# A language-model tower on Trainium2: the second half's first keys made per row tile, residual powers taken last, half of a weight prepared later

## Chip, cores and metric

The kernel runs on all 8 cores of one Trainium2 chip, one sequence of 512 tokens on each core, with no exchange between cores. The metric is the device time in microseconds (us) of the slowest core, as the median of several executions.

## What is computed

Each core looks up 512 token rows of 192 channels, normalises them, runs a bidirectional weighted recurrence over the tokens (attention in the RWKV manner), a gated channel mix and a feed-forward layer. Cut to what matters here:

```python
h = one_hot(ids) @ table                       # (512, 192)
x = layernorm(h)
# attention block
g = ln(x, ln1_w, ln1_b)
k, v, sr = g @ Wk_a.T, g @ Wv_a.T, sigmoid(g @ Wr_a.T)
y = bi_wkv(decay / T, first / T, k, v)         # forward and backward scans with running maxima
x = x + sr * y @ Wo_a.T
g = ln(x, ln2_w, ln2_b)
x = x + sigmoid(g @ Wr_f.T) * (square(relu(g @ Wk_f.T)) @ Wv_f.T)
h = h + x
# feed-forward block
h = h + gelu(layernorm(h) @ in_w.T + in_b) @ out_w
```

## The kernel before

The order of the work is written out by hand: each engine (TensorE is PE in the profile, VectorE is DVE, ScalarE ACT, GpSimd POOL, SyncE SP) has its own program, and semaphores tie them together. Nothing is scheduled by a planner. The names below are those of the kernel.

**Tokens.** The 512 tokens are four row tiles of 128, two of them a half (`half(0)`, `half(1)`). SP issues the weight loads; POOL issues four indirect DMAs that gather the rows into `h0`, and the later weight loads of SP (`raw_kf` first, L249) wait for the last gather. DVE takes mean and variance of each tile (L543, L548) and writes two arguments per tile into `var_arg` (L555 and L556): entry 0 for the residual's layernorm, entry 1 for the two layernorms in a row that feed the attention. POOL raises both to the power of minus one half in one instruction per event (`first_inv_sqrt`, L269), in three events: tiles 0 and 1 together, tile 2, tile 3. DVE then writes `normed` (L570), PE transposes it (`turn_tokens`, L900 and L901: channels 0 to 127 into `turned_a`, the last 128 into `turned_b`), and ACT or DVE applies the affine part while moving it to SBUF: `x_a` (128 channels), `x_b` (64 channels in order in the lower partitions, the same reversed in time in the upper ones). Half 0 lies in PSUM banks 0 and 1, half 1 in banks 6 and 7, so the copies of half 1 wait until both its tiles are transposed (`x_turned` 4).

**Keys.** `keys_a_tall` (L908, contraction over 128 rows) and `keys_a_low` (L918, over 64 rows) fill `key_a`, a half (256 columns) at a time, and DVE scans its running maximum behind each half (`first_maxima_f`, L633). Each float32 matmul stands in the trace as two MATMUL rows. After it PE makes the values (`projection_a`, `projection_b`), the keys of the remaining 64 channels in both directions (`keys_s`), values and receptance (L928, L931), one `keep_warm` and the swap (L1129).

**Recurrence.** Three slots, F (forward), G (backward) and S (the last 64 channels, both directions stacked): DVE makes maxima, distances, scans of denominators and numerators, ACT the exponentials, POOL products, PE the sums (L960). `first_residual` (L576) writes the first two tiles of the residual, `last_shift` (L581) the shift of the others; PE and ACT read them only near 33 us.

**Split weights.** The channel-mix weight `kf_w`, `rf_w` and `in_w` are each split into a high and a low part: ACT copies the raw weight rounded (`high_part`, L370), POOL subtracts it from the raw one (`low_part`, L287). Part 0 holds channels 0 to 127, part 1 the other 64. Both parts of `kf_w` are made before the recurrence; `first_chunks` and `chunks` on PE use them behind it, part 1 last in each product. POOL's `square` makes the squares of the channel mix, `second_residual` adds the rows again.

The few lines that fix the order on PE before the change:

```python
turn_tokens(2)
pe.wait_ge(qkv_in, 16)
keys_a_tall(0)
turn_tokens(3)
keys_a_low(0)
keys_a_tall(1)
keys_a_low(1)
projection_a(value_a, VA)
```

Of the kernel before, what the change touches and what calls it, by code (L numbers as in the profile page):

```python
# [10 lines left out]
ALU = mybir.AluOpType  # L11
# [3 lines left out]
P = 128  # L15
EPS = 1e-5
# [8 lines left out]
def tower(nc, ids_in_dram, table, vecs_in_dram, ident_in_dram, w_qkv, w_qkv_b, w_wo, w_kf, w_rf, w_vf, w_in, w_out, w_ln2, out):  # L25
# [10 lines left out]

    LN = ["mix0", "mix1", "ffn0", "ffn1"]
    SLOTS = ["F", "G", "S"]
    TOKENS = ["tiles01", "tile2", "tile3"]
# [21 lines left out]
    def nth(order, event):  # L61
        return order.index(event) + 1

    with ExitStack() as ctx:
# [62 lines left out]
        still = sb("still", [P, T], F32R)  # L127

        ps = ctx.enter_context(nc.psum_tensor("ps", [P, 8, T], F32))
        turned_a, turned_b = (ps[:, 0], ps[:, 6]), (ps[:, 1], ps[:, 7])  # L130
        key_a = ps[:].rearrange("p b t -> p (b t)")[:, 2 * T + HT:3 * T + HT]
        key_s, value_a, value_rec_b, rec_a, swap_bank = (ps[:, n] for n in (7, 4, 5, 6, 7))
        dist_f = ps[:, 6]
# [128 lines left out]
        def _(pool):  # L262
            g = nc.gpsimd

            def first_inv_sqrt(event):

                h, cols = ((0, slice(0, 2)), (1, slice(0, 1)), (1, slice(1, 2)))[TOKENS.index(event)]
                pool.wait_ge(var_ready, nth(VARIANCES, event))
                g.tensor_tensor(rstd[:, h, :, cols], var_arg[:, h, :, cols], minus_half[:, :, cols], ALU.pow)\  # L269
                    .then_inc(rstd_ready, 1)  # L270

            def inv_sqrt(event):

# [52 lines left out]
            first_inv_sqrt("tiles01")  # L326
            first_inv_sqrt("tile2")
            first_inv_sqrt("tile3")
            low_part(kf_w, raw_kf, kf_high, kf_low, 0)
            low_part(kf_w, raw_kf, kf_high, kf_low, 1)  # L330
            weigh_values(0)
            backward_argument()
            weigh_values(1)
# [7 lines left out]
            low_part(rf_w, raw_rf, rf_high, rf_low, 0)  # L341
            low_part(rf_w, raw_rf, rf_high, rf_low, 1)
            inv_sqrt("mix0")
            pool.wait_ge(normed_ready, nth(LN, "mix0"))
            low_part(in_w, raw_in, in_high, in_low, 0)
            inv_sqrt("mix1")
            square(0)
            low_part(in_w, raw_in, in_high, in_low, 1)
            square(1)
            second_residual()  # L350
# [8 lines left out]
        def _(act):  # L359
# [106 lines left out]
            affine(x_a[:, half(0)], turned_a[0][:, half(0)], slice(0, P), LN1_W).then_inc(xa_ready, 1)  # L466
            affine(x_b[low, half(0)], turned_b[0][up, half(0)], up, LN1_W + 1).then_inc(xb_ready, 1)
            affine(x_b[up, half_rev(0)], turned_b[0][up, half(0)], up, LN1_W + 1).then_inc(xr_ready, 1)
            act.wait_ge(x_turned, 4)
            affine(x_a[:, half(1)], turned_a[1][:, half(1)], slice(0, P), LN1_W).then_inc(xa_ready, 1)  # L470
            act.wait_ge(x1_ready, 1)
            affine(x_b[up, half_rev(1)], turned_b[1][up, half(1)], up, LN1_W + 1).then_inc(xr_ready, 1)
            for part in range(2):
                act.wait_ge(kf_in[part], 16)
                high_part(kf_w, raw_kf, kf_high, part)
            decay_factors(0)
            decay_factors(1)
            weights("F")
# [50 lines left out]
        def _(dve):  # L529
# [19 lines left out]

            def first_variances(h, cols, last):  # L550


                dve.wait_ge(dve_step, last)
                var = mean_var[:, 0, 2 * h + cols.start:2 * h + cols.stop, 1]
                v.tensor_scalar(var_arg[:, h, 0, cols], var, EPS, None, ALU.add)  # L555
                v.tensor_scalar(var_arg[:, h, 1, cols], var, 1.0 + EPS, EPS * EPS, ALU.mult, ALU.add)\  # L556
                    .then_inc(var_ready, 1)

            def variances(event, last):

# [11 lines left out]

            def first_residual(j):

                dve.wait_ge(rstd_ready, nth(TOKENS, ("tiles01", "tiles01", "tile2", "tile3")[j]))
# [3 lines left out]
            def last_shift():  # L579

                v.scalar_tensor_tensor(shift[:], mean_var[:, 0, 2:4, 0], -1.0, rstd[:, 1, 0, :], ALU.mult, ALU.mult)\  # L581
                    .then_inc(shift_ready, 1)

# [42 lines left out]

            def first_maxima_f(h):

                dve.wait_ge(key_filled, h + 1)
# [204 lines left out]
            dve.wait_ge(x_turned, 4)  # L834
# [55 lines left out]
        def _(pe):  # L890
# [5 lines left out]
            def turn_tokens(j):  # L896

                pe.wait_ge(x_normed, j + 1)
                c = slice(j * P, (j + 1) * P)
                nc.tensor.transpose(turned_a[j // 2][:, c], normed[:, j, 0:P], eye)  # L900
                nc.tensor.transpose(turned_b[j // 2][:, c], normed[:, j, C - P:C], eye)\  # L901
                    .then_inc(x_turned, 1)

            def keys_a_tall(h):

                c = half(h)
                pe.wait_ge(xa_ready, h + 1)
                mm(key_a[:, c], qkv_w[:, KA:KA + P], x_a[:, c], start=True, stop=False)  # L908

            def keys_a_low(h):  # L910

                c = half(h)
                pe.wait_ge(qkv_b_in, 16)
                if h:
                    pe.wait_ge(x1_ready, 1)
# [106 lines left out]
            def first_chunks():  # L1022

                events, c = ("kf0.0", "kf0.1", "kf0.2"), half(0)

                def part(m, n, act, **flags):
                    return mm(ring_bank(events[m])[:, 0:HT], kf_w[:, n, m * P:(m + 1) * P], act, **flags)  # L1027

                pe.wait_ge(high_ready, 1)
                for m in range(3):  # L1030
                    free_ring(events[m])
                    part(m, 0, act_a[:, 0, c], start=True, stop=False)
                    part(m, 1, act_a[:, 0, c], start=False, stop=False)
# [3 lines left out]
                pe.wait_ge(low_ready, 2)  # L1037
                for m in range(3):
                    part(m, 2, act_b[:, c], start=False, stop=False)
                    part(m, 3, act_b[:, c], start=False, stop=True).then_inc(ring_filled, 1)  # L1040
# [78 lines left out]
            pe.wait_ge(xr_ready, 2)  # L1119
# [128 lines left out]
```

## Time and profile before

| what | us |
|---|---|
| median of 3 runs | 77.32 |
| lowest and highest of them | 76.85 and 77.47 |
| the profiled execution, its own time | 76.87 |
| its span, first to last instruction, slowest core | 75.0 |
| spans of the eight cores | 74.6 to 75.0 |
| TensorE's granted clock | full (0.999 to 1.0) on every core |

The profile is of one execution on the slowest core. PE is a matmul, PEld a weight load, which runs beside matmuls. A row of the timeline gives start and duration; of several instructions of one line together ("x2") the duration is that of the whole run. The number in brackets is how long the engine had been idle, and for what. L-numbers are lines of the kernel before; in the changed kernel the same instructions stand up to 13 lines further down.

### The profile page before, as it was taken

What the parts mean: (1) busy time and instruction counts of PE and PEld (TensorE: products, weight loads), DVE (VectorE), ACT (ScalarE), POOL (GpSimd) and SP (SyncE); (2) the same over time, 40 slices, a digit from 0 to 9 for tenths busy, and PEclk for the clock granted to TensorE, in tenths of its full rate; (3) what the DMA queues carried; (4) which work ended last, traced back from release to release, by engine and by line L of the source; (5) the groups of instructions that cost most, each with busy time, mean ns of one, the idle gap of its engine ahead of it and who ended that gap; (6) DMA issues with size and microseconds to landing.
All of it is one profiled execution on the core that took longest, in us unless ns stands there. A gap on an engine that the chain in (4) does not pass through costs nothing.

```text
span 75.0 us, 1131 instructions; the slowest of 8 cores (74.6 to 75.0 us)
## 1 busy us (share of the span) xinstructions
PE 67.6 (90%) x365; PEld 54.2 (72%) x365; DVE 50.8 (68%) x147; ACT 41.9 (56%) x82; POOL 38.4 (51%) x43
## 2 busy tenths in 40 slices
PE   0299999999998699999989999999999999999960
PEld 0277884444442446779669999999979989999950
DVE  3530696789999998978987642445539635999720
ACT  6001008839999999999667796400840873680000
POOL 1088774078899999641395969940300259000000
PEclk9999999999999999999999999999999999999999
DMA  0385008989994000000000000000000000100021
GB/s 1 32 164 188 15 14 234 247 174 325 305 303 191 5 0 0 0 0 0 9 0 0 4 0 0 9 0 0 0 0 0 0 4 0 52 0 9 21 84 52
DMA packets 2582, 4.58 MB, mean 61 GB/s; under 512 B 634, under 2 KB 1608, under 8 KB 2576
## 3 DMA queue, kind: packets, MB, share of 16 engines
q1 hardware_dynamic: 2384, 4.40, 21.8%
q0 software_dynamic: 192, 0.10, 0.6%
q8 instruction: 3, 0.05, 0.3%
q14 instruction: 3, 0.02, 0.1%
HBM read 4.40 MB, written 0.39 MB: 64 GB/s over the span
## 4 chain that ended last, share of the span: by engine, by line
PE 55%; DMA 13%; ACT 8%; POOL 8%; issue 6%; DVE 5%; SPq 0%; POOLq 0%; DVEq 0%
PE ps L1060 13%; PE ps L960 9%; DMA raw_kf<-in_w_kf 8%; PE ps L954 3%; PE ps L951 3%; PE ps L957 3%; PE ps L952 3%; PE ps L956 3%; DMA h<-in_table,rows 3%; POOL h L321 3%; PE ps L1089 3%; PE ps L1027 3%; DMA ids<-in_ids 2%; PE ps L943 2%; POOL st_den L303 2%
## 5 line engine op out<-in xcount | busy, mean ns | idle before, releaser
L977 PE MATMUL ps<-still 128*128 128x512 f32 x27 | 10.2, 526 | 3.4 <-DVE still L801 3.4
L977 PEld LDWEIGHTS ps<-still 128*128 128x128 f32 x27 | 6.6, 256 | 5.0 <-DVE still L801 3.4
L276 POOL TENSOR_TENSOR ln_rstd<-ln_arg,minus_half 128x2 f32<-128x2 f32 x4 | 2.9, 727 | 12.2 <-DVE ln_arg L564 12.2
L457 ACT ACTIVATE hid<-ps,vecs 128x256 f32<-128x256 f32 x12 | 5.7, 476 | 4.7 <-PE ps L957 3.5
L1060 PE MATMUL ps<-vf_w,hid 128*128 128x192 f32 x48 | 8.3, 326 | 0.0
L1060 PEld LDWEIGHTS ps<-vf_w,hid 128*128 128x128 f32 x48 | 7.7, 190 | 0.0
L321 POOL DMA_INDIRECT h<-in_table,rows x4 | 4.2, 1058 | 3.8 <-issue 3.8
L315 POOL TENSOR_TENSOR hid<-hid 128x256 f32<-128x256 f32 x9 | 5.3, 615 | 0.6 <-ACT hid L455 0.6
L287 POOL TENSOR_TENSOR kf_w<-raw_kf,kf_w 128x768 fp32r<-128x768 f32 x2 | 3.6, 1816 | 3.5 <-ACT kf_w L370 3.5
L455 ACT ACTIVATE hid<-ps 128x256 f32<-128x256 f32 x12 | 4.3, 381 | 1.5 <-PE ps L957 1.0
L1060 PE MATMUL ps<-out_w,hid 128*128 128x192 f32 x24 | 4.2, 326 | 0.0
L287 POOL TENSOR_TENSOR in_w<-raw_in,in_w 128x768 fp32r<-128x768 f32 x2 | 3.7, 1842 | 0.6 <-DVE normed L598 0.6
L1060 PEld LDWEIGHTS ps<-out_w,hid 128*128 128x128 f32 x24 | 3.9, 190 | 0.0
L654 DVE TENSOR_TENSOR_SCAN st_num<-ps,ev 128x511 f32<-128x511 f32 x3 | 3.6, 1202 | 0.3 <-POOL ev L298 0.3
L785 DVE TENSOR_TENSOR hid_split<-hid,hid_split 128x128 fp32r<-128x128 f32 x12 | 3.5, 292 | 0.4
L543 DVE BATCH_NORM_STATS2 stats<-h 128x6 f32<-128x192 f32 x4 | 1.3, 356 | 3.5 <-DMA h<-in_table,rows 3.5
L654 DVE TENSOR_TENSOR_SCAN st_den<-ps,new_in 128x511 f32<-128x511 f32 x3 | 3.6, 1212 | 0.0
L951 PE MATMUL ps<-act_a,in_w 128*128 128x256 f32 x12 | 3.6, 303 | 0.0
L450 ACT ACTIVATE gate<-ps 128x384 f32<-128x384 f32 x2 | 1.0, 491 | 4.7 <-PE ps L1052 4.6
L745 DVE TENSOR_TENSOR hid<-hid,ps 128x256 f32<-128x256 f32 x3 | 1.3, 421 | 3.3 <-ACT hid L455 3.3
L1089 PE MATMUL ps<-out_split,hid_split 128*128 128x384 f32 x12 | 3.5, 355 | 0.0
L954 PE MATMUL ps<-act_a,in_w 128*128 128x256 f32 x12 | 3.4, 282 | 0.0
(185 smaller groups left out, 207.7 us busy)
## 6 DMA issues: line engine op xcount, KB each, us to landing
raw_kf<-in_w_kf SPq DMA_DIRECT2D x2, 384.0 KB, 4.7
raw_in<-in_w_in SPq DMA_DIRECT2D x1, 768.0 KB, 9.0
vf_w<-in_w_vf SPq DMA_DIRECT2D x1, 576.0 KB, 10.5
out_w<-in_w_out SPq DMA_DIRECT2D x1, 576.0 KB, 12.4
qkv_w<-in_w_qkv SPq DMA_DIRECT2D x1, 416.0 KB
out<-resid SPq DMA_DIRECT2D x4, 96.0 KB, 1.6
wo_w<-in_w_wo SPq DMA_DIRECT2D x1, 288.0 KB, 6.8
raw_rf<-in_w_rf SPq DMA_DIRECT2D x1, 192.0 KB, 6.5
```

The lines of the kernel that those rows point to most:

```text
L287: g.tensor_tensor(dst[:, 2 * part + 1, :], raw[:, part, :], dst[:, 2 * part, :].bitcast(F32), ALU.subtract).then_inc(low, 1)
L315: g.tensor_tensor(x, x, x, ALU.mult).then_inc(pool_squared, 1)
L321: g.indirect_dma_start(out=h0[:, j, :], out_offset=None, in_=table, in_offset=bass.IndirectOffsetOnAxis(ap=rows[:, j:j + 1], axis=0), boun ...
L455: a.activation(hid[:, m, half(h)], bank[:, 0:HT], ACT.Relu).then_inc(relu_ready, 1)
L457: a.activation(hid[:, m, half(h)], bank[:, 0:HT], ACT.Gelu, bias=vecs[:, B_IN + m:B_IN + m + 1])\
L654: v.tensor_tensor_scan(state[:, s, write][:, o], keep_bank[s][:, read][:, o], new[:, s, read][:, o], 0.0, ALU.mult, ALU.add).then_inc(st_r ...
L951: mm(o, w[:, 0, cols], act_a[:, 0, c], start=True, stop=False)
L954: mm(o, w[:, 0, cols], act_a[:, 1, c], start=False, stop=False)
L960: ins = mm(bank, lhs, rhs, start=first, stop=done is not None)
L977: mm(bank, still[:, 0:P], still[:], start=True, stop=True)
L1060: ins = mm(o, hid[:, m, j * P:(j + 1) * P], w[:, m, :], start=(m == 0), stop=(m == NH - 1))
L1089: ins = mm(bank, high, out_split[:, m, :, :], start=(m == 0), stop=(m == NH - 1))
```

## The change

1. **Powers.** `first_variances` writes only the attention's argument; a new `residual_variances` writes the residual's argument of all four tiles at once. POOL's three events become smaller (2, 1 and 1 elements in place of 4, 2 and 2), and a fourth event, "residuals", with 4 elements follows them. `first_residual` and `last_shift` wait for it and move on DVE from before the copy of `x_b` to between the two first scans.
2. **Keys of half 1 per row tile.** Tile 2 is transposed into banks 6 and 4, tile 3 into banks 7 and 5. The copies to `x_a` and `x_b`, and the two key matmuls, are made per tile, of 128 columns. ACT moves the reversed copy of half 0 behind those of tiles 2 and 3, and PE waits for both reversed copies (`xr_ready` 2) before `projection_a` in place of before `projection_b`, since the values are written into bank 4.
3. **Half of the channel-mix weight.** ACT's rounded copy of part 1 of `kf_w` moves from before the decay factors to behind the last table load, ahead of `normalise_odd(0)`. POOL's subtraction moves to where the first part of `in_w` was split, and that one moves behind `square(0)`. PE waits for part 0 at the start of `first_chunks`, and for part 1 before its part 1 products.

The diff, cut to its core:

```diff
-        turned_a, turned_b = (ps[:, 0], ps[:, 6]), (ps[:, 1], ps[:, 7])
+        turned_a = [ps[:, n, j * P:(j + 1) * P] for j, n in enumerate((0, 0, 6, 7))]
+        turned_b = [ps[:, n, m * P:(m + 1) * P] for m, n in ((0, 1), (1, 1), (2, 4), (2, 5))]
...
             first_inv_sqrt("tile3")
+            first_inv_sqrt("residuals")
             low_part(kf_w, raw_kf, kf_high, kf_low, 0)
-            low_part(kf_w, raw_kf, kf_high, kf_low, 1)
...
             inv_sqrt("mix0")
-            pool.wait_ge(normed_ready, nth(LN, "mix0"))
-            low_part(in_w, raw_in, in_high, in_low, 0)
+            low_part(kf_w, raw_kf, kf_high, kf_low, 1)
             inv_sqrt("mix1")
             square(0)
+            low_part(in_w, raw_in, in_high, in_low, 0)
             low_part(in_w, raw_in, in_high, in_low, 1)
...
-            act.wait_ge(x_turned, 4)
-            affine(x_a[:, half(1)], turned_a[1][:, half(1)], slice(0, P), LN1_W).then_inc(xa_ready, 1)
-            act.wait_ge(x1_ready, 1)
-            affine(x_b[up, half_rev(1)], turned_b[1][up, half(1)], up, LN1_W + 1).then_inc(xr_ready, 1)
-            for part in range(2):
-                act.wait_ge(kf_in[part], 16)
-                high_part(kf_w, raw_kf, kf_high, part)
+            for j in (2, 3):
+                act.wait_ge(x_turned, j + 1)
+                affine(x_a[:, j * P:(j + 1) * P], turned_a[j], slice(0, P), LN1_W).then_inc(xa_ready, 1)
+            affine(x_b[up, half_rev(0)], ps[up, 1, half(0)], up, LN1_W + 1).then_inc(xr_ready, 1)
+            act.wait_ge(x1_ready, 2)
+            affine(x_b[up, half_rev(1)].rearrange("p (j t) -> p j t", j=2), ps[up, 4:6, 2 * P:3 * P],
+                   up, LN1_W + 1).then_inc(xr_ready, 1)
+            act.wait_ge(kf_in[0], 16)
+            high_part(kf_w, raw_kf, kf_high, 0)
...
             a.preload_act_table_set("gelu_and_others")
+            act.wait_ge(kf_in[1], 16)
+            high_part(kf_w, raw_kf, kf_high, 1)
             normalise_odd(0)
...
             var = mean_var[:, 0, 2 * h + cols.start:2 * h + cols.stop, 1]
-            v.tensor_scalar(var_arg[:, h, 0, cols], var, EPS, None, ALU.add)
...
+            def residual_variances():
+                var = mean_var[:, 0, :, 1].rearrange("p (h j) -> p h j", h=2)
+                v.tensor_scalar(var_arg[:, :, 0, :], var, EPS, None, ALU.add).then_inc(var_ready, 1)
...
             normalise_token(2)
+            residual_variances()
             normalise_token(3)
-            last_shift()
-            first_residual(0)
-            first_residual(1)
...
-            affine(x_b[low, half(1)], turned_b[1][up, half(1)], up, LN1_W + 1).then_inc(x1_ready, 1)
+            for j in (2, 3):
+                dve.wait_ge(x_turned, j + 1)
+                affine(x_b[low, j * P:(j + 1) * P], turned_b[j][up, :], up, LN1_W + 1).then_inc(x1_ready, 1)
             first_maxima_f(0)
+            first_residual(0)
+            first_residual(1)
+            last_shift()
             first_maxima_f(1)
...
             keys_a_tall(1)
             keys_a_low(1)
+            keys_a_tall(2)
+            keys_a_low(2)
+            pe.wait_ge(xr_ready, 2)
             projection_a(value_a, VA)
...
-            pe.wait_ge(kf_low, 2)
+            pe.wait_ge(kf_low, 1)
             first_chunks()
```

How the instructions stand. PE from the first key matmul to the first values, before:

```order
L908 MATMUL ps<-x_a,qkv_w 128x256
L900 MATMUL ps<-ident,normed 128x128
L901 MATMUL ps<-ident,normed 128x128
L918 MATMUL ps<-x_b,qkv_b 128x256
L908 MATMUL ps<-x_a,qkv_w 128x256
L918 MATMUL ps<-x_b,qkv_b 128x256
L928 MATMUL ps<-x_a,qkv_w 128x512
L931 MATMUL ps<-x_b,qkv_b 128x512
```

and after the change:

```order
L918 MATMUL ps<-x_a,qkv_w 128x256
L910 MATMUL ps<-ident,normed 128x128
L911 MATMUL ps<-ident,normed 128x128
L928 MATMUL ps<-x_b,qkv_b 128x256
L918 MATMUL ps<-x_a,qkv_w 128x128
L928 MATMUL ps<-x_b,qkv_b 128x128
L918 MATMUL ps<-x_a,qkv_w 128x128
L928 MATMUL ps<-x_b,qkv_b 128x128
L938 MATMUL ps<-x_a,qkv_w 128x512
L941 MATMUL ps<-x_b,qkv_b 128x512
```

L908 and L918 (now L918 and L928) are the tall and the low key matmul, L928 (now L938) the first value projection. One pair of 256 columns has become two pairs of 128.

DVE from the normalisation of tiles 2 and 3 to the second scan, before:

```order
L570 TENSOR_SCALAR normed<-h,mean_var,rstd 128x192 x2
L581 SCALAR_TENSOR_TENSOR shift<-mean_var,rstd 128x2
L576 TENSOR_SCALAR resid<-h,mean_var,rstd 128x192 x2
L612 TENSOR_SCALAR x_b<-ps,vecs 64x256
L633 SCALAR_TENSOR_TENSOR mx<-wu,ps 128x256
L633 SCALAR_TENSOR_TENSOR mx<-wu,mx,ps 128x256
```

and after the change:

```order
L578 TENSOR_SCALAR normed<-h,mean_var,rstd 128x192
L565 TENSOR_SCALAR var_arg<-mean_var 128x2x2
L578 TENSOR_SCALAR normed<-h,mean_var,rstd 128x192
L621 TENSOR_SCALAR x_b<-ps,vecs 64x128 x2
L642 SCALAR_TENSOR_TENSOR mx<-wu,ps 128x256
L584 TENSOR_SCALAR resid<-h,mean_var,rstd 128x192 x2
L590 SCALAR_TENSOR_TENSOR shift<-mean_var,rstd 128x2
L642 SCALAR_TENSOR_TENSOR mx<-wu,mx,ps 128x256
```

`x_b` is now copied by two instructions, `var_arg` of the residuals has come in ahead of the last `normed`, and `resid` and `shift` stand between the two scans (`mx`).

POOL from the second split weight to the end of the squares, before:

```order
L287 TENSOR_TENSOR rf_w<-raw_rf,rf_w 128x192 x2
L276 TENSOR_TENSOR ln_rstd<-ln_arg,minus_half 128x2
L287 TENSOR_TENSOR in_w<-raw_in,in_w 128x768
L276 TENSOR_TENSOR ln_rstd<-ln_arg,minus_half 128x2
L315 TENSOR_TENSOR hid<-hid 128x256 x6
L287 TENSOR_TENSOR in_w<-raw_in,in_w 128x768
L315 TENSOR_TENSOR hid<-hid 128x256 x3
```

and after the change:

```order
L289 TENSOR_TENSOR rf_w<-raw_rf,rf_w 128x192 x2
L278 TENSOR_TENSOR ln_rstd<-ln_arg,minus_half 128x2
L289 TENSOR_TENSOR kf_w<-raw_kf,kf_w 128x768
L278 TENSOR_TENSOR ln_rstd<-ln_arg,minus_half 128x2
L317 TENSOR_TENSOR hid<-hid 128x256 x6
L289 TENSOR_TENSOR in_w<-raw_in,in_w 128x768 x2
L317 TENSOR_TENSOR hid<-hid 128x256 x3
```

The second part of `kf_w` stands where the first of `in_w` stood, and both parts of `in_w` now stand between the two groups of squares (`hid`).

## Rows read from the trace of the kernel before

**Rows 1.** One stretch: its length, busy us of PE, PEld, DVE, ACT, POOL, clock

```profile
15.60:24.70 9.10, 8.97 (x21) 3.79 (x21) 8.92 (x11) 8.52 (x17) 8.69 (x7) 1.00 0.85 266
```

**Rows 2.** Chain that ended last: start us, us, engine and line

```profile
9.36 1.05 POOL rstd L269
...
11.62 0.15 DVE var_arg L555
...
11.92 0.77 POOL rstd L269
...
24.85 8.15 PE ps L960 x28
```

**Rows 3.** Timeline before the first scans: start us, us, engine [idle before]

```profile
10.35 0.81 SPq L249 DMA_DIRECT2D raw_kf<-in_w_kf  x2
...
11.02 0.35 DVE L543 BATCH_NORM_STATS2 stats<-h 128x6 f32<-128x192 f32 x1
...
11.70 0.14 DVE L556 TENSOR_SCALAR var_arg<-mean_var 128x1 f32<-128x1 f32 x1
...
12.71 0.38 DVE L570 TENSOR_SCALAR normed<-h,mean_var,rstd 128x192 f32<-128x192 f32 x1 [0.59 <-POOL rstd L269]
...
13.08 0.66 DVE L576 TENSOR_SCALAR resid<-h,mean_var,rstd 128x192 f32<-128x192 f32 x2
...
13.78 0.55 DVE L612 TENSOR_SCALAR x_b<-ps,vecs 64x256 f32<-64x256 f32 x1
...
14.36 0.69 DVE L633 TENSOR_TENSOR_SCAN mx<-wu,ps 128x256 f32<-128x256 f32 x1
...
15.60 0.75 DVE L633 TENSOR_TENSOR_SCAN mx<-wu,mx,ps 128x256 f32<-128x256 f32 x1 [0.56 <-PE ps L918]
```

**Rows 4.** Groups by form, line 269 on POOL: busy us, mean ns

```profile
L269 POOL TENSOR_TENSOR rstd<-var_arg,minus_half 128x2 f32<-128x2 f32 x2 | 1.5, 756 | 0.8 <-DVE var_arg L556 0.8
...
L269 POOL TENSOR_TENSOR rstd<-var_arg,minus_half 128x4 f32<-128x4 f32 x1 | 1.0, 1042 | 0.6 <-DVE var_arg L556 0.6
```

**Rows 5.** Timeline of PE: transposes, keys, values, the swap

```profile
12.46 0.60 PE L908 MATMUL ps<-x_a,qkv_w 128*128 128x256 f32 x2
...
13.15 0.33 PE L900 MATMUL ps<-ident,normed 128*128 128x128 f32 x1
...
13.52 0.70 PE L918 MATMUL ps<-x_b,qkv_b 64*128 64x256 f32 x2
...
14.87 0.70 PE L918 MATMUL ps<-x_b,qkv_b 64*128 64x256 f32 x2
...
15.49 1.12 PE L928 MATMUL ps<-x_a,qkv_w 128*128 128x512 f32 x2
...
16.46 1.02 PE L931 MATMUL ps<-x_b,qkv_b 128*128 128x512 f32 x2
...
23.55 1.02 PE L1129 MATMUL ps<-dist_s,ident 128*128 128x512 f32 x2
```

**Rows 6.** Timeline of ACT before the decay factors

```profile
14.36 0.56 ACT L378 ACTIVATE x_b<-ps,vecs 64x256 f32<-64x256 f32 x1 [0.17 <-DVE x_b L612]
...
16.35 0.84 ACT L370 ACTIVATE kf_w<-raw_kf 128x768 fp32r<-128x768 f32 x1 [0.56 <-DMA raw_kf<-in_w_kf]
...
17.21 0.60 ACT L404 ACTIVATE new_in<-ps 128x512 f32<-128x512 f32 x1
```

**Rows 7.** Timeline of ACT, POOL and PEld from 37 us on

```profile
37.05 0.46 ACT L385 ACTIVATE normed<-normed,ln_rstd 128x192 f32<-128x192 f32 x1 [0.92 <-DVE normed L589]
...
37.45 1.84 POOL L287 TENSOR_TENSOR in_w<-raw_in,in_w 128x768 fp32r<-128x768 f32 x1 [0.64 <-DVE normed L598]
...
39.77 0.78 PEld L1027 LDWEIGHTS ps<-act_b,kf_w 128*128 128x128 f32 x6
...
46.86 1.75 POOL L315 TENSOR_TENSOR hid<-hid 128x256 f32<-128x256 f32 x3
...
53.33 0.71 POOL L276 TENSOR_TENSOR ln_rstd<-ln_arg,minus_half 128x2 f32<-128x2 f32 x1 [3.77 <-DVE ln_arg L564]
```

More of the change, by code:

```diff
@@ L38, in tower @@
     SLOTS = ["F", "G", "S"]
-    TOKENS = ["tiles01", "tile2", "tile3"]
+    TOKENS = ["tiles01", "tile2", "tile3", "residuals"]
     VARIANCES = TOKENS + LN
@@ L265, in first_inv_sqrt @@
             def first_inv_sqrt(event):
-                h, cols = ((0, slice(0, 2)), (1, slice(0, 1)), (1, slice(1, 2)))[TOKENS.index(event)]
+                h, k, cols = ((0, 1, slice(0, 2)), (1, 1, slice(0, 1)), (1, 1, slice(1, 2)),
+                              (slice(0, 2), 0, slice(0, 2)))[TOKENS.index(event)]
+                power = minus_half[:] if event == "residuals" else minus_half[:, 0, cols]
                 pool.wait_ge(var_ready, nth(VARIANCES, event))
-                g.tensor_tensor(rstd[:, h, :, cols], var_arg[:, h, :, cols], minus_half[:, :, cols], ALU.pow)\
-                    .then_inc(rstd_ready, 1)
+                g.tensor_tensor(rstd[:, h, k, cols], var_arg[:, h, k, cols], power, ALU.pow).then_inc(rstd_ready, 1)
             def inv_sqrt(event):
@@ L465, in _ @@
             act.wait_ge(x_turned, 2)
-            affine(x_a[:, half(0)], turned_a[0][:, half(0)], slice(0, P), LN1_W).then_inc(xa_ready, 1)
-            affine(x_b[low, half(0)], turned_b[0][up, half(0)], up, LN1_W + 1).then_inc(xb_ready, 1)
-            affine(x_b[up, half_rev(0)], turned_b[0][up, half(0)], up, LN1_W + 1).then_inc(xr_ready, 1)
-            act.wait_ge(x_turned, 4)
-            affine(x_a[:, half(1)], turned_a[1][:, half(1)], slice(0, P), LN1_W).then_inc(xa_ready, 1)
-            act.wait_ge(x1_ready, 1)
-            affine(x_b[up, half_rev(1)], turned_b[1][up, half(1)], up, LN1_W + 1).then_inc(xr_ready, 1)
-            for part in range(2):
-                act.wait_ge(kf_in[part], 16)
-                high_part(kf_w, raw_kf, kf_high, part)
+            affine(x_a[:, half(0)], ps[:, 0, half(0)], slice(0, P), LN1_W).then_inc(xa_ready, 1)
+            affine(x_b[low, half(0)], ps[up, 1, half(0)], up, LN1_W + 1).then_inc(xb_ready, 1)
+            for j in (2, 3):
[7 more added lines that the diff above has]
+            high_part(kf_w, raw_kf, kf_high, 0)
             decay_factors(0)
@@ L573, in first_residual @@
             def first_residual(j):
-                dve.wait_ge(rstd_ready, nth(TOKENS, ("tiles01", "tiles01", "tile2", "tile3")[j]))
+                dve.wait_ge(rstd_ready, nth(TOKENS, "residuals"))
                 v.tensor_scalar(resid[:, j, :], h0[:, j, :], mean_var[:, 0, j, 0:1], rstd[:, j // 2, 0, j % 2:j % 2 + 1],
@@ L579, in last_shift @@
             def last_shift():
+                dve.wait_ge(rstd_ready, nth(TOKENS, "residuals"))
                 v.scalar_tensor_tensor(shift[:], mean_var[:, 0, 2:4, 0], -1.0, rstd[:, 1, 0, :], ALU.mult, ALU.mult)\
@@ L627, in first_maxima_f @@
             def first_maxima_f(h):
-                dve.wait_ge(key_filled, h + 1)
+                dve.wait_ge(key_filled, 2 * h + 1)
                 if h:
@@ L833, in _ @@
             low, up = slice(0, CB), slice(CB, P)
-            dve.wait_ge(x_turned, 4)
-            affine(x_b[low, half(1)], turned_b[1][up, half(1)], up, LN1_W + 1).then_inc(x1_ready, 1)
+            for j in (2, 3):
+                dve.wait_ge(x_turned, j + 1)
+                affine(x_b[low, j * P:(j + 1) * P], turned_b[j][up, :], up, LN1_W + 1).then_inc(x1_ready, 1)
             first_maxima_f(0)
+            first_residual(0)
+            first_residual(1)
+            last_shift()
             first_maxima_f(1)
@@ L898, in turn_tokens, with keys_a_tall, keys_a_low @@
                 pe.wait_ge(x_normed, j + 1)
-                c = slice(j * P, (j + 1) * P)
-                nc.tensor.transpose(turned_a[j // 2][:, c], normed[:, j, 0:P], eye)
-                nc.tensor.transpose(turned_b[j // 2][:, c], normed[:, j, C - P:C], eye)\
+                nc.tensor.transpose(turned_a[j], normed[:, j, 0:P], eye)
+                nc.tensor.transpose(turned_b[j], normed[:, j, C - P:C], eye)\
                     .then_inc(x_turned, 1)
-            def keys_a_tall(h):
-                c = half(h)
-                pe.wait_ge(xa_ready, h + 1)
+            def keys_a_tall(n):
+                c = (half(0), slice(2 * P, 3 * P), slice(3 * P, 4 * P))[n]
+                pe.wait_ge(xa_ready, n + 1)
                 mm(key_a[:, c], qkv_w[:, KA:KA + P], x_a[:, c], start=True, stop=False)
-            def keys_a_low(h):
-                c = half(h)
+            def keys_a_low(n):
+                c = (half(0), slice(2 * P, 3 * P), slice(3 * P, 4 * P))[n]
                 pe.wait_ge(qkv_b_in, 16)
-                if h:
-                    pe.wait_ge(x1_ready, 1)
+                if n:
+                    pe.wait_ge(x1_ready, n)
                 else:
@@ L1037, in first_chunks @@
                 pe.wait_ge(low_ready, 2)
+                pe.wait_ge(kf_low, 2)
                 for m in range(3):
@@ L1116, in _ @@
             keys_a_low(1)
+            keys_a_tall(2)
+            keys_a_low(2)
+            pe.wait_ge(xr_ready, 2)
             projection_a(value_a, VA)
             pe.wait_ge(pad_ready, 1)
-            pe.wait_ge(xr_ready, 2)
             projection_b(value_a, VA, value_filled)
```

## Prediction

> **What bounds the kernel now.** I read the table of windows first, then the chain that ended last, then the timelines of the engines before and after the recurrence. From 15.6 to 24.7 us three engines are nearly full at once: of 9.10 us PE is busy 8.97, DVE 8.92, POOL 8.69, ACT 8.52, and the clock is full [rows 1]. Every one of them starts on the second scan of the first keys, so the whole recurrence moves with the start of that scan, at 15.60, for which DVE had waited 0.56 us on PE's low key matmul [rows 3]. Behind it the chain runs on DVE to 24.85 and then on PE [rows 2]; PE has little room meanwhile, since from 15.49 on it works without a hole and ends the swap at 23.55 + 1.02 = 24.57, 0.28 before the next piece of the chain. No DMA is on that stretch: the reader is to see that a gain there is a gain at the end, if nothing later has a fixed time. The loads that later stages need were issued from 10.35 on and don't depend on the recurrence; nothing in the chain after 24.85 waits for one.
>
> So there are three questions: how much sooner does the second scan start, does PE's row of projections start as much sooner, and does the work that was moved behind the recurrence find room.
>
> **Powers.** The chain goes through POOL's power of tiles 0 and 1 (9.36, 1.05 us), and again through that of tile 3 (11.92, 0.77 us) [rows 2]. With 4 elements it takes 1.042 us, with 2 it takes 0.756 [rows 4], so 0.143 per element, and a single one by that line 0.61. I have no row of one element; the ends are 0.76 (no cheaper than two) and 0.38 (half of two); 0.61 lies on the line and nearest to the row of two. DVE's second argument (L556 at 11.70) started 0.08 behind the first (L555 at 11.62), and with one instruction per event that 0.08 goes too [rows 2, 3]. The first event is 0.08 + 0.29 = 0.37 us shorter. The statistics of tile 3 started at 11.02, directly behind the two normalisations that waited for that power, and SP, which waits for the last gather, had already issued at 10.35 [rows 3]; so the gather isn't late and the statistics start at about 10.65. From there to the power of tile 3 it was 0.90 us and is now 0.82, the power ends 0.16 sooner, and the last `normed` starts at 12.71 - 0.37 - 0.08 - 0.15 = 12.11 in place of 12.71 [rows 3]. PE's last transpose goes from 13.15 to 12.55 [rows 5]. The tall key matmul of half 0 ahead of it moves by only the 0.37, from 12.46 to 12.09; its two passes keep PE until about 12.5 (its 0.60 includes the drain of the last pass), so it just lets the transpose through. Term: 0.60 us sooner, and between 0.45 and 0.64 with the ends of the power.
>
> The new argument for the residuals (DVE) falls in DVE's wait of 0.59 us for POOL, and costs nothing [rows 3]. The new power of 4 elements lies on POOL behind tile 3, from about 12.1 to 13.1. POOL has nothing else to do then, and its first reader on DVE comes at 14.4. Without that cover of 1.3 us DVE would stall between the scans.
>
> **Keys on PE.** From the last transpose to the low key matmul of half 0: 13.15 to 13.52, 0.37. A pair of passes over 256 columns took 14.87 to 15.49, 0.62 us; one over 512 columns took 15.49 to 16.46, 0.97 us [rows 5]. That line gives 0.27 fixed and 0.35 per 256 columns, so 0.44 for 128. The trace has no float32 pair of 128 columns between these two shapes of weights. The ends are 0.31 (half of 0.62, nothing fixed) and 0.62 (nothing saved). I take 0.44. Then, after the change: low 0 at 12.92, tall of tile 2 at 13.54, low 13.98, tall of tile 3 at 14.42, low 14.86, values 15.30. With a pair of P us the last low matmul starts at 13.54 + 3P. From its start to the scan it was 15.60 - 14.87 = 0.73, of which 0.62 - P goes. So the scan can start at 13.65 + 4P: 15.41 for P = 0.44. It breaks even with 15.60 at P = 0.49. The copies are ready long before: the copies of tile 3 can start 0.4 to 0.5 behind the last transpose, near 13.0, as 64 x 256 took DVE 0.55 and ACT 0.56 [rows 3, 6], even undiminished pieces end by 13.6, and they are wanted at 14.42 and 14.86.
>
> The Trainium skill ("TensorE: Matmul & The Clock Gate", Back-to-back issue gap) says that in a stream of weight loads and matmuls the spacing is set by both, and gives about 81 ns at 128 columns against 131 ns at 512. By a straight line between these two, 256 columns would cost 98 ns, and halving them would save only 17%: an estimated P of 0.51, with the scan at 15.7 and no gain left. This trace shows a steeper fall, 0.97 to 0.62 from 512 to 256 [rows 5], and has nothing at 128.
>
> **DVE between the scans.** The first scan stands behind the low matmul of half 0: before 13.52 to 14.36, now 12.92 + 0.84 = 13.76 at the latest. It takes 0.69, the two residuals 0.66 [rows 3], the shift some 0.1 (a tiny operation like L556, 0.14 [rows 3]): DVE is free for the second scan at 15.2. PE's 15.41 is later, so the residuals hide, with 0.2 to spare. Were PE faster, DVE would set the scan at 15.2.
>
> **PE's row of projections.** It started at 15.49 and starts at 15.30, 0.19 sooner, the same as the scan. The new wait ahead of `projection_a` is for ACT's two reversed copies. ACT takes the copies of tile 2 and 3, the last from 13.0, then two of 0.56 [rows 6]: it is done at about 14.7 to 14.8. Margin 0.5 us. What is queued behind that wait is everything PE does, so beyond the margin the whole recurrence would be late.
>
> **ACT and POOL in the recurrence.** ACT waited 0.56 us for the second part of `raw_kf`, copied it from 16.35 to 17.19, and took the first distance at 17.21 [rows 6]. Had that copy stayed, ACT would have had no gain at all: this part of the change removes no time of its own, it lets the gain of the others through. POOL loses a subtraction of some 1.8 us there, in the stretch where it was 8.69 of 9.10 busy, and starts its first product with ACT's factor.
>
> **Behind the recurrence.** ACT's copy (0.84) goes into the 0.92 us that ACT idled ahead of `normalise_odd(0)` at 37.05 [rows 6, 7]: it fits with 0.08 left. POOL's subtraction (1.84) then starts with the old one of `in_w`, at about 37.1, and ends near 38.9; PE wants part 1 from 39.77 [rows 7]. Margin 0.8. On POOL 1.84 us more now stand ahead of the last squares, 46.86 to 48.6 before, to 50.4 after; the residual addition follows them until 51.5, and the next power is at 53.33 [rows 7]. POOL idled 3.77 us ahead of it, so this costs nothing. If the cover at ACT were gone, the price is up to 0.84 us on the path.
>
> **The sum.** Against the profiled execution, whose own time is 76.87 us (span 75.0): second scan 0.19 sooner, PE's row 0.19 sooner, the rest at nothing: 76.7. That execution lies 0.45 under the median of the three runs, 77.32. The mean of those three and it is 77.13, which less 0.19 is 76.9. I give 76.8, between the two.
>
> **Rivals.**
> 1. Each half pair costs about half (P 0.31 to 0.38), and DVE becomes the bound at 15.2. For it: P is a line through two points, and the 0.60 of L908 at 12.46 looks shorter than the 0.70 of the others [rows 5]. Gain 0.4: 76.5.
> 2. The time is only in part in the columns. P is 0.49 to 0.53, the upper one halfway between my 0.44 and the 0.62 of nothing saved, and the shorter powers are eaten by two more pairs: scan between 15.6 and 15.8, 0 to 0.2 later, 77.0. For it: the fixed part of 0.27 is more than half of my P. The Trainium skill's spacing rule named above comes to this.
> 3. Slower: the four small pairs cost as much as large ones. P is 0.62, the scan starts at 13.65 + 2.48 = 16.13 and the values at 16.0, 0.5 later than before. It decides against the change from P = 0.49 on. For it: both L918 pairs take the same 0.70 with a wait ahead of them. Against it: 512 to 256 columns did save 0.35. Then 77.4.
> 4. The gain arrives at 37 us and the copy on ACT doesn't fit: a copy 0.2 longer or a later table load takes back all. Scan at 15.4, but the odd transposes unmoved: 77.1. Against it: the copies took 0.84 each time.
> 5. The change doesn't do what it says: the last transpose stays at 13.15, because something other than the power releases it (the gather, or the key matmul in front). Then P = 0.44 makes the scan 0.4 later and the result 77.5. Against it: SP at 10.35 [rows 3].
>
> **Chances.** Forecast 45% (own range 76.5 to 77.1), rival 1 20%, rival 2 17%, rival 3 9%, rival 4 5%, rival 5 4%. The runs before differ by 0.6 us, which is about what a measurement of this kernel can't tell from no change (1%, 0.77 us). To be faster by over 1% takes rival 1 with something on top: I give 14%. Slower by over 1% takes rival 3 or 5 with the same: 8%. Within 1%: 78%. The range reaches to rivals 1 and 3 with half the spread of the runs: 76.2 to 77.5.
>
> **What would show it.** In the profile after: powers of about 0.76, 0.6, 0.6 and 1.04 us; last transpose near 12.55; four key pairs 0.44 apart; second scan near 15.4 with a short wait for PE; no hole on PE before the values; `normalise_odd(0)` on ACT with hardly any idle ahead of it; part 1 products on PE without a wait; POOL idle some 1.9 us ahead of the third layernorm power. I am wrong if the pairs aren't shorter, if the scan waits for DVE's own residuals, or if the first products behind the recurrence don't move with the second scan.

## The result and the profile after

| what | before | after |
|---|---|---|
| median, us | 77.14 (5 runs, 76.84 to 77.47) | 78.52 (5 runs, 78.15 to 79.65) |
| ratio of the runs, 95% interval | | 1.018 (1.0144 to 1.0216) |
| spans of the cores in the profiled run | 74.6 to 75.0 | 76.0 to 77.8 |

The changed kernel is 1.4 us slower. In its profiled execution core 0 ran part of its way at a lower granted clock (0.978 as a mean, span 77.8), which the four other executions don't show (their longest core took 76.4 to 76.7); the rows below are of core 1, span 76.3, clock 1.0.

The timeline of DVE and PE on core 1 up to the second scan (start us, us, engine, line, [idle before]) answers to [rows 3] and [rows 5]:

```profile
12.04 0.38 DVE L578 TENSOR_SCALAR normed<-h,mean_var,rstd 128x192 f32<-128x192 f32 x1 [0.37 <-POOL rstd L272]
...
12.47 0.14 PEld L910 LDWEIGHTS ps<-ident,normed 128*128 128x128 f32 x1
...
12.87 0.29 PEld L928 LDWEIGHTS ps<-x_b,qkv_b 64*128 64x128 f32 x2 [0.17 <-issue]
...
13.92 0.48 PE L928 MATMUL ps<-x_b,qkv_b 64*128 64x128 f32 x2
...
14.21 0.65 DVE L584 TENSOR_SCALAR resid<-h,mean_var,rstd 128x192 f32<-128x192 f32 x2
...
14.75 0.49 PE L928 MATMUL ps<-x_b,qkv_b 64*128 64x128 f32 x2
...
15.16 1.13 PE L938 MATMUL ps<-x_a,qkv_w 128*128 128x512 f32 x2
...
15.27 0.75 DVE L642 TENSOR_TENSOR_SCAN mx<-wu,mx,ps 128x256 f32<-128x256 f32 x1 [0.35 <-PE ps L928]
```

The last `normed` starts at 12.04, the last transpose at 12.47, and the second scan at 15.27. From one low key matmul to the next part it takes 0.41 us (14.75 to 15.16). The groups by form of the power on the same core (busy us, mean ns) answer to [rows 4]:

```profile
L272 POOL TENSOR_TENSOR rstd<-var_arg,minus_half 128x1 f32<-128x1 f32 x2 | 1.2, 622 | 0.9 <-DVE var_arg L559 0.9
...
L272 POOL TENSOR_TENSOR rstd<-var_arg,minus_half 128x4 f32<-128x4 f32 x1 | 1.0, 1009 | 0.0
...
L272 POOL TENSOR_TENSOR rstd<-var_arg,minus_half 128x2 f32<-128x2 f32 x1 | 0.7, 733 | 0.1
```

And the chain that ended last on core 1 (start us, us), which answers to [rows 2]:

```profile
15.27 0.76 DVE mx L642
...
24.52 8.16 PE ps L970 x28
...
36.05 0.67 DVE normed L598 x2
...
36.74 1.93 DVE normed L607
...
38.71 0.33 PE ps L953
```

PE's run of sums starts at 24.52, 0.33 ahead of core 7 before (24.85, the slowest core then). So far this core is ahead. Then there is one piece of 1.93 us on DVE, `normed L607`. Line 607 is `normalise_even`, on 192 columns. Before, on core 7, the same instruction took 0.32 us:

```profile
37.05 0.32 DVE L598 TENSOR_SCALAR normed<-normed,ln_rstd 128x192 f32<-128x192 f32 x1
```

The timeline of core 1 from 35.8 us, ACT, POOL, DVE and PE, beside [rows 7]:

```profile
35.81 0.84 ACT L372 ACTIVATE kf_w<-raw_kf 128x768 fp32r<-128x768 f32 x1
...
36.73 1.80 POOL L289 TENSOR_TENSOR kf_w<-raw_kf,kf_w 128x768 fp32r<-128x768 f32 x1 [0.23 <-ACT kf_w L372]
...
36.74 0.46 ACT L387 ACTIVATE normed<-normed,ln_rstd 128x192 f32<-128x192 f32 x1
...
36.74 1.92 DVE L607 TENSOR_SCALAR normed<-normed,ln_rstd 128x192 f32<-128x192 f32 x1
...
38.71 0.33 PE L953 MATMUL ps<-ident,normed 128*128 128x128 f32 x1 [1.45 <-DVE normed L607]
```

POOL's subtraction of part 1 of `kf_w` starts at 36.73 and ends at 38.53. DVE's instruction is entered at 36.74 and ends at 38.66, 0.13 behind POOL's end. On all eight cores it takes 1.92 or 1.93 us, and the two records start within 0.01 us of each other. On core 1 PE, which wants it for the transposes, idles 1.45 us. In [rows 7] POOL's subtraction there has "[0.64 <-DVE normed L598]" ahead of it: it had waited for just that instruction. The change took the wait (`normed_ready` of mix0) out together with the subtraction that it moved.

From there on, this core runs 1.3 us behind core 7 of before: the sums were 0.33 early, the stall is 1.92 - 0.32 = 1.60, and 1.60 - 0.33 = 1.27.

### The profile page after: what moved, and what is told of

Its sections match the earlier page's. It is cut to its first block, busy times and chain, and to the rows that moved or that the text cites. A ratio compares the mean times of both kernels' runs of the same rounds, so it can differ in the third digit from the quotient of the medians.

```text
span 77.8 us, 1140 instructions; the slowest of 8 cores (76.0 to 77.8 us)
## 1 busy us (share of the span) xinstructions
PE 68.9 (89%) x369; PEld 55.5 (71%) x369; DVE 52.2 (67%) x146; ACT 42.3 (54%) x83; POOL 39.1 (50%) x44
## 4 chain that ended last, share of the span: by engine, by line
PE 60%; DVE 22%; issue 5%; DMA 5%; POOL 3%; ACT 1%; POOLq 0%; DVEq 0%
PE ps L1071 13%; PE ps L970 10%; PE ps L1037 4%; PE ps L961 3%; PE ps L966 3%; PE ps L964 3%; PE ps L962 3%; PE ps L967 3%; PE ps L1100 3%; DVE mx L651 3%; DMA h<-in_table,rows 3%; DVE normed L607 2%; DMA ids<-in_ids 2%; PE ps L953 2%; PE ps L928 2%
## 5 line engine op out<-in xcount | busy, mean ns | idle before, releaser
L987 PE MATMUL ps<-still 128*128 128x512 f32 x27 | 9.2, 483 | 3.4 <-DVE still L810 3.4
L987 PEld LDWEIGHTS ps<-still 128*128 128x128 f32 x27 | 5.9, 230 | 4.8 <-DVE still L810 3.4
L380 ACT ACTIVATE x_a<-ps,vecs 128x128 f32<-128x128 f32 (+1 forms) x3 | 1.5, 493 | 4.5 <-PE ps L911 4.5
L961 PE MATMUL ps<-act_a,in_w 128*128 128x256 f32 x12 | 3.6, 304 | 0.0
L953 PE MATMUL ps<-ident,normed 128*128 128x128 f32 x8 | 2.1, 290 | 1.7 <-DVE normed L607 1.5
L300 POOL TENSOR_TENSOR ev<-new_in,vA 128x512 f32<-128x512 f32 x2 | 2.5, 1272 | 2.0 <-ACT new_in L414 2.0
## 6 DMA issues: line engine op xcount, KB each, us to landing
vf_w<-in_w_vf SPq DMA_DIRECT2D x1, 576.0 KB, 10.1
```

Of the source, the lines that this page charges most:

```text
L953: nc.tensor.transpose(bank_a[:, c], normed[:, j, 0:P], eye)
L961: mm(o, w[:, 0, cols], act_a[:, 0, c], start=True, stop=False)
L987: mm(bank, still[:, 0:P], still[:], start=True, stop=True)
```

## Experiments

**The wait alone, put back and taken away.** `e1_guard` is the changed kernel with the removed wait put back ahead of the subtraction that now stands in that place:

```diff
             inv_sqrt("mix0")
+            pool.wait_ge(normed_ready, nth(LN, "mix0"))
             low_part(kf_w, raw_kf, kf_high, kf_low, 1)
```

> The changed kernel with one wait put back: POOL's subtraction of part 1 of kf_w waits for normed_ready of mix0, as the subtraction of in_w did before the change. Theory A (DVE's normalise_even is blocked for the whole length of a POOL subtraction that starts 0.01 us ahead of it, which the removed wait had prevented): normalise_even takes 0.32 us again instead of 1.92, POOL starts behind it and ends near 38.6, ahead of PE's need; time 1.6 us below the changed kernel and 0.3 below the kernel before, 76.8 to 76.9 by a median before of 77.14, ratio 0.996. Theory B (ACT's copy ahead of normalise_odd is what makes the stage late): no difference from the changed kernel, 78.5, ratio 1.018.

Measured: 76.84 us against 76.91 for before, ratio 0.9984 (0.9969 to 0.9999). `e2_before_no_guard` is the kernel before with the same line taken away ahead of `low_part(in_w, raw_in, in_high, in_low, 0)`.

> The kernel before with only that wait taken away, so that POOL subtracts the first part of in_w as soon as the power is done. Theory A: the subtraction starts near 36.8, ahead of normalise_even at 37.05, which is blocked until about 38.65 and takes 1.7 to 1.9 us in place of 0.32; time 1.3 to 1.6 us above before, ratio 1.017 to 1.021. Theory B: nothing else has changed, ratio 1.00.

Measured: 78.14 us, ratio 1.0177 (1.0138 to 1.0216). One line out of the kernel before makes a slowdown of the same size as the change did, and the same line back in takes all of it away. Timelines of POOL and of DVE, first without the wait (e2, core 6), then with it (e1, core 2):

```profile
36.55 1.81 POOL L287 TENSOR_TENSOR in_w<-raw_in,in_w 128x768 fp32r<-128x768 f32 x1
...
36.83 1.65 DVE L597 TENSOR_SCALAR normed<-normed,ln_rstd 128x192 f32<-128x192 f32 x1
```

```profile
37.48 1.82 POOL L289 TENSOR_TENSOR kf_w<-raw_kf,kf_w 128x768 fp32r<-128x768 f32 x1 [0.64 <-DVE normed L608]
...
37.08 0.32 DVE L608 TENSOR_SCALAR normed<-normed,ln_rstd 128x192 f32<-128x192 f32 x1
```

Without the wait POOL goes at 36.55, DVE at 36.83, and DVE ends at 38.48, 0.12 behind POOL's end at 38.36. With it DVE takes 0.32 and POOL starts behind. ACT's copy, which my rival 4 suspected, is in e1 where the change put it, and costs nothing: theory B falls. What is short of the expectation in e1 is the size of the gain, 0.1 us and not 0.3; that is taken up below.

**Which DVE instruction is blocked.** `e3_psum_form` leaves the wait out and changes only the form of the blocked instruction, that of the first half (`h` is 0):

```diff
-                v.tensor_scalar(normed[:, j, :], normed[:, j, :], ln_rstd[:, e, 0:1], None, ALU.mult)\
-                    .then_inc(normed_ready, 1)
+                if h:
+                    ins = v.tensor_scalar(normed[:, j, :], normed[:, j, :], ln_rstd[:, e, 0:1], None, ALU.mult)
+                else:
+                    ins = v.scalar_tensor_tensor(normed[:, j, :], normed[:, j, :], ln_rstd[:, e, 0:1],
+                                                 attention_bank(j), ALU.mult, ALU.bypass)
+                ins.then_inc(normed_ready, 1)
```

> The changed kernel, without the wait, but normalise_even of the first half written as a scalar_tensor_tensor whose second input lies in PSUM and is not used (0.41 us by L589's rows, instead of 0.32). Theory A with the cause in the form of the DVE instruction (a one-source form with both ends in SBUF claims what POOL holds, a form with one SBUF input does not): it runs beside POOL's subtraction at some 0.41 us, time 0.2 us below the kernel before, ratio 0.997. Theory C (any DVE instruction is held back by a POOL instruction there): still 1.9 us and ratio 1.018.

Measured: 76.94 us, ratio 0.9993 (0.9974 to 1.0012). The slowdown is gone; of the gain over the kernel before that was expected nothing can be told, as in e1. Timelines of POOL and DVE in e3 (core 4):

```profile
36.98 1.83 POOL L289 TENSOR_TENSOR kf_w<-raw_kf,kf_w 128x768 fp32r<-128x768 f32 x1 [0.24 <-ACT kf_w L372]
...
36.98 0.41 DVE L610 SCALAR_TENSOR_TENSOR normed<-normed,ln_rstd,ps 128x192 f32<-128x192 f32 x1
```

Both start at 36.98, and DVE takes 0.41 us beside POOL's 1.83. So it isn't POOL's work at that time as such which holds DVE, and theory C falls: the `tensor_scalar` that reads and writes SBUF is held while POOL subtracts, and the form with one input in SBUF and one in PSUM isn't.

**How long.** `e4_halves` cuts POOL's subtraction in two:

```diff
-            low_part(kf_w, raw_kf, kf_high, kf_low, 1)
+            pool.wait_ge(kf_high, 2)
+            for c in (slice(0, HID // 2), slice(HID // 2, HID)):
+                ins = g.tensor_tensor(kf_w[:, 3, c], raw_kf[:, 1, c], kf_w[:, 2, c].bitcast(F32), ALU.subtract)
+            ins.then_inc(kf_low, 1)
```

> The changed kernel, without the wait, but POOL's subtraction of part 1 of kf_w in two instructions of 384 columns, some 0.95 us each. Theory A, where the block lasts as long as the one POOL instruction that came first: normalise_even ends behind the first of the two, takes about 1.05 us, and the time is 0.85 to 0.9 below the changed kernel, ratio 1.007. If DVE had to wait for POOL's whole work, or shared bandwidth with it: 1.9 us as before, ratio 1.018.

Measured: 77.66 us, ratio 1.009 (1.0062 to 1.0118). Its rows (core 6):

```profile
37.15 1.98 POOL L348 TENSOR_TENSOR kf_w<-raw_kf,kf_w 128x384 fp32r<-128x384 f32 x2 [0.25 <-ACT kf_w L375]
...
37.14 1.12 DVE L610 TENSOR_SCALAR normed<-normed,ln_rstd 128x192 f32<-128x192 f32 x1
```

DVE takes 1.12 us beside two POOL instructions that take 1.98 together, about 1.0 each. It ends at 38.26, 0.11 behind the end of the first (38.15), and doesn't wait for the second, which ends at 39.13. With shared bandwidth, or if DVE had to wait for all of POOL's work, it would have taken as long as before. Two things stay open. DVE's record starts 0.01 us before POOL's here, 0.02 before it on cores 3 and 7, and DVE is held all the same, so the starts in the records don't tell which instruction came first; and no run here shows POOL held by DVE. And DVE's instruction takes 0.32 us alone but ends only 0.11 to 0.13 behind POOL's, so by the records the last 0.2 us of POOL's instruction didn't hold it.

The Trainium skill ("SBUF — State Buffer", Who interferes with whom) says that GpSimd's only pair of SBUF ports is the second pair of VectorE; that a VectorE instruction which uses both pairs, as `tensor_scalar` can, and a GpSimd instruction exclude each other for the whole of whichever came first; and that a VectorE instruction with at most one SBUF input outside those modes doesn't contend. The changed kernel, e2, e4 and e3 agree in this, with 1.92, 1.65, 1.12 and 0.41 us on DVE, but for the 0.2 us and the order of the starts named above. That the two-port mode is what claims the pair here is the page's statement; the runs show that it depends on the form.

**Where the rest of the gain went.** In e1 the sums should have been 0.3 us early on every core, and the slowest core wasn't. Read off the eight cores, before against e1, the start of the second scan was 15.19 to 15.60 and is 14.98 to 15.63. Cores 2, 3 and 7 of e1 are late at the scan (15.59 to 15.63, the others 14.98 to 15.22), and they are its longest, with spans of 75.0 to 75.1 against 74.4 to 74.7. The first rows of PE and the normalisations of DVE on one of them (core 7):

```profile
7.37 3.84 PE L988 MATMUL ps<-still 128*128 128x512 f32 x12
...
11.05 0.27 PE L911 MATMUL ps<-ident,normed 128*128 128x128 f32 x1
...
9.71 0.67 DVE L579 TENSOR_SCALAR normed<-h,mean_var,rstd 128x192 f32<-128x192 f32 x2
...
11.79 0.38 DVE L579 TENSOR_SCALAR normed<-h,mean_var,rstd 128x192 f32<-128x192 f32 x1 [0.37 <-POOL rstd L272]
...
15.61 0.75 DVE L643 TENSOR_TENSOR_SCAN mx<-wu,mx,ps 128x256 f32<-128x256 f32 x1 [0.35 <-PE ps L929]
```

The first normalisation is entered at 9.71, so its row is ready near 10.1, and still PE makes the first transpose at 11.05: it is busy with the 21 warm-up matmuls on `still`, which end at 11.21. On core 0 of the same run they ended at 9.86, the first transpose came at 10.32 and the scan at 15.12. A 512-column matmul there takes 0.79 us by its record in the early part and 0.39 later, and the time of the switch differs from core to core; the granted clock in the windows is shown as 1.00 all the while, so what switches is not told by these rows. `e5_guard_warm18` has 18 of them, with the wait; `e6_before_warm18` is the kernel before with 18:

```diff
-            keep_warm(ps[:, 5], 21)
+            keep_warm(ps[:, 5], 18)
```

> The guarded kernel (e1_guard) with 18 in place of 21 of the matmuls on still that PE runs ahead of the first transposes. In e1_guard these end at 9.9 to 10.0 us on some cores and at 11.2 on others, where the first transpose then comes at 11.05 although its rows were ready at 10.1, and the second scan at 15.6 in place of 15.0 to 15.2. Theory D (on those cores the warm-up holds back the start, and hides the shorter powers): all cores have the second scan by 15.3, time 0.3 to 0.4 us below before, ratio 0.995. Theory E (the late cores are late by their gather or by chance): no difference from e1_guard, ratio 0.998.

> The kernel before with 18 of these matmuls. Theory D: it matters less here, since the power of four elements lets the first normed through only near 10.1 to 10.4 and the slowest core had its warm-up done at 9.92; ratio 0.998 to 1.000. If the fewer warm-up matmuls alone gave what e5 gives, 0.995.

Measured: e5 76.76 us against 77.30, ratio 0.9926 (0.9908 to 0.9945); e6 77.20, ratio 0.9985 (0.9968 to 1.0001). In e5 the warm-up ends by 10.42 on every core, and the scans start at 15.15 to 15.56, the last on a core whose first `normed` was itself late (10.27). So on no core does the warm-up hold the first transpose any more, as theory D has it, and the fewer matmuls by themselves give the kernel before nothing that can be told. But five of the eight scans are later than the 15.3 of the expectation, and what the three matmuls are worth in time isn't shown: e1 and e5 ran on different chips, with 76.84 and 76.76 us, and the larger gap of e5 to the kernel before may come from the weight load taken up next.

**Half of the weight.** `e7_old_weights` is e5 with part 3 taken back, ACT's copy and POOL's subtraction both:

```diff
             low_part(kf_w, raw_kf, kf_high, kf_low, 0)
+            low_part(kf_w, raw_kf, kf_high, kf_low, 1)
...
             high_part(kf_w, raw_kf, kf_high, 0)
+            act.wait_ge(kf_in[1], 16)
+            high_part(kf_w, raw_kf, kf_high, 1)
...
             a.preload_act_table_set("gelu_and_others")
-            act.wait_ge(kf_in[1], 16)
-            high_part(kf_w, raw_kf, kf_high, 1)
```

> e5_guard_warm18 with part 3 of the change taken back: ACT copies part 1 of kf_w ahead of the decay factors again, POOL subtracts it there, the first part of in_w again behind the power of mix0, with its wait. As I argued in the prediction, ACT waits for that part of raw_kf until about 16.3 and is free at 17.2, so ACT's row of exponentials doesn't move though the scan does: 0.2 to 0.3 us above e5, ratio 0.999. If the copy had a place there all the same: as e5, 0.995.

Measured: 77.14 us, ratio 0.9978 (0.9957 to 0.9999), 0.4 us above e5 on the same chip. ACT on core 6 of e7, whose second scan started at 15.29:

```profile
14.52 0.84 ACT L373 ACTIVATE kf_w<-raw_kf 128x768 fp32r<-128x768 f32 x1
...
16.80 0.84 ACT L373 ACTIVATE kf_w<-raw_kf 128x768 fp32r<-128x768 f32 x1 [1.44 <-DMA raw_kf<-in_w_kf]
...
17.67 0.60 ACT L407 ACTIVATE new_in<-ps 128x512 f32<-128x512 f32 x1
```

ACT waits 1.44 us for the load of the second part and takes the first distance at 17.67, although DVE ended it at 16.83. On the eight cores that start lies between 16.76 and 17.67; with the copy moved (e5), between 16.72 and 17.13. The landing of this load varies: in e6 the kernel before had the first distance at 17.97 and 18.25 on two cores, and these were its slowest, spans 75.4 and 75.7. The kernel before was at 77.30 us on that chip and at 76.91 on the one of e1 to e4; if the load is the reason, which isn't shown, the ratios of e5 to e8 flatter every kernel with part 3 moved.

The profile of the kernel before shows the same thing, on a core that the prediction didn't read. Its core 1 has a span of 75.0 us, as core 7 has, with the second scan at 15.19 and not 15.60. The chain that ended last there:

```profile
10.65 5.98 DMA raw_kf<-in_w_kf
16.66 0.84 ACT kf_w L370
17.53 0.60 ACT new_in L404
```

On cores 0 and 1 of that execution the recurrence hung on this load and not on the scan.

**The split of the keys.** `e8_halves_keys` is e5 with part 2 taken back: the old banks, one copy each to `x_a` and `x_b`, and on PE

```diff
-                c = (half(0), slice(2 * P, 3 * P), slice(3 * P, 4 * P))[n]
+                c = half(n)
...
             keys_a_tall(1)
             keys_a_low(1)
-            keys_a_tall(2)
-            keys_a_low(2)
-            pe.wait_ge(xr_ready, 2)
             projection_a(value_a, VA)
             pe.wait_ge(pad_ready, 1)
+            pe.wait_ge(xr_ready, 2)
             projection_b(value_a, VA, value_filled)
```

> e5_guard_warm18 with part 2 of the change taken back: the second half's keys as one pair of 256 columns each again, in the old banks, powers and weights as changed. In the changed kernel a pair of 128 columns took 0.41 us, so four of them 1.65 against 1.25 for two of 256, and the copies of half 1 (0.56 in place of two of 0.46) are ready 0.1 to 0.2 later. Theory F (the split costs more than it gives): last low matmul at 14.3, scan near 15.05, 0.1 to 0.2 us below e5, ratio 0.993. Theory G (the split is what the gain came from): 0.2 above e5, ratio 0.998.

Measured: 76.47 us, ratio 0.9896 (0.9877 to 0.9916), 0.3 us below e5 on the same chip; the expectation had 0.1 to 0.2 for theory F. PE on its slowest core:

```profile
12.98 0.70 PE L926 MATMUL ps<-x_b,qkv_b 64*128 64x256 f32 x2
...
13.71 0.70 PE L916 MATMUL ps<-x_a,qkv_w 128*128 128x256 f32 x2
...
14.34 0.70 PE L926 MATMUL ps<-x_b,qkv_b 64*128 64x256 f32 x2
...
14.96 1.12 PE L936 MATMUL ps<-x_a,qkv_w 128*128 128x512 f32 x2
```

From the low matmul of half 0 to the values it takes 12.98 to 14.96, 1.98 us, with a short wait for the copy of `x_a`; in the changed kernel it took 12.87 to 15.16, 2.29. The split starts its first part earlier and ends its last part later. Theory F holds and G falls.

`e10_halves_warm21` is e8 with 21 warm-up matmuls again.

> e8_halves_keys with the 21 warm-up matmuls of the kernel before in place of 18, so that the warm-up is the only difference. Theory D: on the cores where these matmuls end at 11.1 to 11.2 the first transpose comes at 11.0 and not at 10.2 to 10.6, the slowest core is one of them, and 0.2 to 0.4 us of e8's gain is lost: ratio 0.993 to 0.995. If the number of warm-up matmuls doesn't matter: 0.990 as e8.

Measured: 76.68 us against 76.88, ratio 0.9954 (0.9932 to 0.9977). Seven of its cores have spans of 74.1 to 74.3, and one has 75.0, on which the warm-up ended at 11.39 and the second scan started at 15.61, against 14.70 on a core where it ended at 10.48. e8 has 74.2 to 74.6 on all eight. How much of the difference in ratio (0.9896 to 0.9954) is the warm-up and how much the other chip's kernel before stays open, since they ran on different chips.

## Why the prediction was wrong

1. **The step that failed** is "POOL's subtraction (1.84) then starts with the old one of `in_w`, at about 37.1", and with it the term of the sum for the work moved behind the recurrence, "the rest at nothing". I asked of the moved work only if it finds a hole and is done in time, not what it does to the engine beside it. The old subtraction started at 37.45 because a wait held it there, the diff takes that wait out, and [rows 7] shows the wait with its releaser. I read it as idle time of POOL and asked for nothing in its place. The start was wrong too: without the wait POOL started at 36.73 on core 1 and not at 37.1, within 0.01 us of the DVE instruction that the transposes need. That instruction took 1.92 us in place of 0.32, so the term at nothing measured 1.6 us. e1 and e2 show it in both directions, e3 and e4 that it hangs on the form of DVE's instruction and on the length of POOL's.
2. **No rival had it.** Rival 4 had the place and not the cause (ACT), with a price of 0.2; rivals 3 and 5, at 77.4 and 77.5, lay near my upper end for causes that didn't occur.
3. **Powers:** right. 0.733, 0.622 and 1.009 us for 2, 1 and 4 elements; expected 0.76, 0.6 and 1.04.
4. **Key pairs:** 0.41 us, expected 0.44, so the form of the estimate held: a line with a large fixed part. The estimate of 0.51 by the spacing rule of the Trainium skill ("TensorE: Matmul & The Clock Gate", Back-to-back issue gap) isn't borne out for this pair of shapes. But I only asked if four small pairs were cheap enough to leave a gain, and never set them against two of 256 columns behind the same powers: 4 x 0.41 = 1.64 against 2 x 0.62 = 1.24. My own numbers had the loss in them: the last transpose 0.60 sooner but the scan only 0.19, and rival 5 says that the split by itself makes the scan 0.4 later. e8 shows that the split loses 0.3 us.
5. **Second scan:** the start moved by 0.15 us as a median over the cores (15.30 to 15.15), expected 0.19. The last `normed` moved by 0.47 as a median (12.39 to 11.92), expected 0.60: before the change DVE had waited 0.50 us for the first power on core 7, but at most 0.23 on the others. On the slowest core the scan didn't move (15.60 before, 15.68 on core 6 after), since PE's warm-up holds the first transpose there. I had rows of one core, the slowest before, where PE idled 1.05 us ahead of that transpose; on six of the eight the warm-up lasted until 10.7 to 11.2 even before the change.
6. **ACT's copy moved away:** "it lets the gain of the others through" was right, but "removes no time of its own" was too modest: e7 shows 0.4 us for part 3, and its rows a load that lands at different times. "No DMA is on that stretch" held for the core I read, and not for cores 0 and 1 of the same execution. How much of the 0.4 is POOL's subtraction isn't separated.
7. **ACT's 0.84 in 0.92, POOL's later squares:** right. On core 1 the copy ran from 35.81 to 36.65 ahead of `normalise_odd` at 36.74, part 1 was there before PE's first products reached it, and POOL idled 1.86 us ahead of the third layernorm's power, expected 1.9.

So with the wait put back the change gives 0.1 us where 0.19 was forecast, and that this is near is partly luck: one of the three parts is worth more than I said, one is a loss, and the warm-up hides the gain of the powers on late cores. In the change as made, all of it lies under one removed wait.

## What to carry to other kernels

A wait between GpSimd and VectorE that no data needs may be there to keep them apart. Before moving or removing one, look at what VectorE runs in the same microsecond. Here a `tensor_scalar` from SBUF to SBUF took 1.92 us in place of 0.32 beside a GpSimd subtraction of 1.8. Where such an instruction is the critical one, let it go first, or give it a form that isn't held (one input in PSUM cost 0.09 us here and saved 1.5). And when an edit shortens the start of a kernel, read the start on all cores, and compare a split with the unsplit form behind the same other edits, not with the kernel before.

## What the hardware showed unasked

- The same 21 warm-up matmuls, started at 3.3 to 3.6 us, end between 9.7 and 11.4 us, depending on the core and on the execution.
- The load of the second part of `raw_kf`, issued in the same way each time, let ACT start its copy at 16.35 in [rows 6], at 16.80 in e7's rows and at 17.38 on core 4 of e6.
